# A graph layer with residual and layer norm: the beginning reordered, with edges on two queues and one full first chunk

## The edit

The edge lists: dst is loaded on SyncE's queue and src on ScalarE's, where both were on SyncE's. The partial chunk is now the one with the lowest edges, taken last, so that the first chunk taken is full, and group g is loaded after 2g+1 adds. SyncE issues four copies at the start instead of ten, and the other six behind or between the first loads of h and x; four copies can be under way instead of two. W2 and b2 are loaded, and W2 is split, later. The first aggregation, and the first add, stand before the check of the flag. Steps 0 and 1 hold other chunks in other slots: chunks 4 and 5 in step 0, chunks 6 to 9 in step 1, where it was 4 to 7 and 8 to 9. In step 0 the transposition and split of group 1 come two slots later. For the chunks outside the loops GpSimd no longer copies the column of indices before a gather or an add. The bounds of the flag are set for the new position of the partial chunk.

```diff
     n_chunks = -(-n_edges // P)
-    rows_low = 96
+    head = n_edges - (n_chunks - 1) * P
+    rows_low = 97
     rows_high = n_chunks - rows_low
-    tail = n_edges - (n_chunks - 1) * P
-    assert rows_low < rows_high <= P
+    assert rows_low < rows_high <= P and head < P
...
     lead_chunks, lead_blocks = 4, 10
+    first_blocks = 4
     n_blocks = n_nodes // gw + 1
...
         def column(chunk):
-            return bass.ds(n_chunks - 1 - chunk_no(chunk), 1)
+            first = n_chunks - 1 - chunk_no(chunk)
+            return slice(first, first + 1) if isinstance(first, int) else bass.ds(first, 1)
...
             if is_first(step):
-                return 0, lead_chunks + i
-            if i < 2 and (looped(step) or 1 <= step[1] <= last_chunk_step):
+                return (0, lead_chunks + i - 2) if i >= 2 else None
+            if not looped(step) and step[1] == 1:
+                return 0, 6 + i
+            if i < 2 and (looped(step) or step[1] <= last_chunk_step):
                 return step[0], 2 * step[1] + 6 + i
...
-            if is_first(step):
-                return 0, 6 + i
-            if i >= 2 and (looped(step) or 1 <= step[1] < last_chunk_step):
+            if not looped(step) and step[1] < 2:
+                return 0, 4 + 4 * step[1] + i
+            if i >= 2 and (looped(step) or step[1] < last_chunk_step):
                 return step[0], 2 * step[1] + 6 + i
             return None
...
+        def turn_in(step, i):
...
+            at = i - (2 if is_first(step) else 0)
+            return at if 0 <= at < 2 and group_exists(plus(step, 1)) else None
...
+        def lows_in(step, i):
...
+            if not group_exists(plus(step, 1)):
+                return ()
+            if is_first(step):
+                return (0, 1) if i == TPG - 1 else ()
+            return (i - 1,) if 1 <= i < 3 else ()
...
+        def load_edges(eng, array, rows, done, pads):
+            middle = head + (rows_low - 1) * P
+            eng.wait_ge(pads_set, pads)
+            eng.dma_start(rows[0:rows_high, 1, :], array[middle:n_edges].rearrange("(r e) -> r e", e=P)
+                          ).then_inc(done, 16)
+            eng.dma_start(rows[1:rows_low, 0, :], array[head:middle].rearrange("(r e) -> r e", e=P)
+                          ).then_inc(done, 16)
+            eng.dma_start(rows[0:1, 0, 0:head], array[0:head].rearrange("(r e) -> r e", e=head)).then_inc(done, 16)
...
         @block.sync
         def _(sp):
-            for array, rows, done in ((src, src_i, src_in), (dst, dst_i, dst_in)):
-                sp.wait_ge(pads_set, 1 if array is src else 2)
-                full = rows_low * P
-                sp.dma_start(rows[0:rows_low, 0, :], array[0:full].rearrange("(r e) -> r e", e=P)).then_inc(done, 16)
-                sp.dma_start(rows[0:rows_high - 1, 1, :],
-                             array[full:n_edges - tail].rearrange("(r e) -> r e", e=P)).then_inc(done, 16)
-                sp.dma_start(rows[rows_high - 1:rows_high, 1, 0:tail],
-                             array[n_edges - tail:n_edges].rearrange("(r e) -> r e", e=tail)).then_inc(done, 16)
...
-            def copy_block(j, parity, rows):
-                sp.dma_start(h_all[rows, :], x[rows, :]).then_inc(copied[parity], 16)
+            load_edges(sp, dst, dst_i, dst_in, 2)
...
-            for j in range(lead_blocks):
-                wait(sp, copied[j % 2], 16 * (j // 2))
-                copy_block(j, j % 2, block_rows(j) if j else slice(n_nodes - top_rows, n_nodes))
+            def copy_block(j, q, rows):
+                sp.dma_start(h_all[rows, :], x[rows, :]).then_inc(copied[q], 16)
...
+            def copy_early(j):
+                wait(sp, copied[j % 4], 16 * (j // 4))
+                copy_block(j, j % 4, block_rows(j) if j else slice(n_nodes - top_rows, n_nodes))
...
+            for j in range(first_blocks):
+                copy_early(j)
...
                 a, skip = group[1] % 2, skipped(group)
-                wait_apart(sp, (added, 16 * 2 * (number(group) + 1)), (turned, 2 * number(group) - 2))
+                chunks = n_chunks if not looped(group) and group[1] == last else 2 * number(group) + 1
+                wait_apart(sp, (added, 16 * chunks), (turned, 2 * number(group) - 2))
                 for c in range(kb_n):
...
+            copy_early(4)
+            load_h((0, 0))
+            copy_early(5)
+            copy_early(6)
             load_x((0, 0))
-            load_h((0, 0))
+            load_h((0, 1))
+            for j in range(7, lead_blocks):
+                copy_early(j)
             load_x((0, 1))
-            load_h((0, 1))
...
                         j = 2 * number(step) + lead_blocks + parity
-                        wait_apart(sp, (copied[parity], 16 * (number(step) + lead_blocks // 2)))
-                        copy_block(j, parity, block_rows(j))
+                        k = 2 * step[1] + lead_blocks + parity
+                        wait_apart(sp, (copied[k % 4], 16 * (step[0] + k // 4)))
+                        copy_block(j, k % 4, block_rows(j))
                 if not is_first(step) and step[1] != 1 and group_exists(step):
...
+            def wait_for_copies(chunk):
+                m, k = later(chunk, 3)
+                wait_apart(pool, *[(copied[q], 16 * (m + (k + 3 - q) // 4)) for q in range(4)])
...
+            def add_early(k):
+                wait_for_copies((0, k))
+                add_sums((0, k))
+                gather((0, k + n_nbr))
...
+            pool.wait_ge(puts_known, 1)
+            add_early(0)
...
             pool.wait_ge(flag_made, 2)
...
                 pool.nop()
...
-            pool.wait_ge(puts_known, 1)
...
-            def wait_for_copies(chunk):
-                blocks = later(chunk, 3)
-                wait_apart(pool, (copied[0], 16 * (2 * blocks[0] + (blocks[1] + 1) // 2)),
-                           (copied[1], 16 * (2 * blocks[0] + blocks[1] // 2)))
...
-            for k in range(lead_chunks):
-                wait_for_copies((0, k))
-                add_sums((0, k))
-                gather((0, k + n_nbr))
+            for k in range(1, lead_chunks):
+                add_early(k)
...
+            split_nbr_hi((0, 0))
+            split_nbr_hi((0, 1))
+            take_sums((0, 0))
+            act.dma_start(w_stage[1], w2.rearrange("(k p) n -> p k n", p=P)).then_inc(w_in[1], 16)
+            act.dma_start(b2_rows[:], b2.rearrange("(o n) -> o n", o=1).to_broadcast([P, d])
+                          ).then_inc(consts_in, 16)
             act.wait_ge(w_in[0], 64)
             nc.scalar.copy(w1_hi[:], w_stage[0]).then_inc(w_hi_done, 1)
-            for k in range(lead_chunks):
-                split_nbr_hi((0, k))
-                take_sums((0, k))
+            split_nbr_hi((0, 2))
+            take_sums((0, 1))
+            split_nbr_hi((0, 3))
+            take_sums((0, 2))
             act.wait_ge(eps_set, 1)
...
                 split_ht_hi((0, 0), b)
-            act.wait_ge(w_in[1], 16)
-            nc.scalar.copy(w2_hi[:], w_stage[1]).then_inc(w_hi_done, 1)
-            for k in range(lead_chunks, lead_chunks + 2):
-                split_nbr_hi((0, k))
+            take_sums((0, 3))
             act.wait_ge(consts_in, 32)
...
                         nc.scalar.copy(r_hi[a][:, i, skip:gw], relu_f[i % 2][:, skip:gw]).then_inc(r_hi_done, 1)
-                    if i < 2 and group_exists(plus(step, 1)):
-                        split_ht_hi(plus(step, 1), i)
+                    if is_first(step) and i == 1:
+                        act.wait_ge(w_in[1], 16)
+                        nc.scalar.copy(w2_hi[:], w_stage[1]).then_inc(w_hi_done, 1)
+                    if turn_in(step, i) is not None:
+                        split_ht_hi(plus(step, 1), turn_in(step, i))
                     if chunk_split_in(step, i) is not None:
...
-            for k in range(lead_chunks):
-                split_nbr_lo((0, k))
+            split_nbr_lo((0, 0))
+            dve.wait_ge(flag_made, 2)
+            misfits = dve.value_load(misfit_i[:], min_val=0, max_val=2 * n_edges)
+            with dve.If(misfits > 0):
+                sum_for_second()
+                dve.nop()
...
+            split_nbr_lo((0, 1))
             split_weights_lo(0, w1_hi, w1_lo)
+            split_nbr_lo((0, 2))
+            split_nbr_lo((0, 3))
             for b in range(2):
...
                 split_ht_lo((0, 0), b)
-            split_weights_lo(1, w2_hi, w2_lo)
-            for k in range(lead_chunks, lead_chunks + 2):
-                split_nbr_lo((0, k))
-            dve.wait_ge(consts_in, 32)
...
                                         ).then_inc(xb_done, 1)
-                    if i < 2 and group_exists(plus(step, 1)):
-                        turn(plus(step, 1), i)
+                    if turn_in(step, i) is not None and not is_first(step):
+                        turn(plus(step, 1), turn_in(step, i))
                     if group_exists(step):
...
```

(64 more changed lines are left out.)

## What the kernel has to compute

```python
agg = jax.ops.segment_sum(x[src], dst, num_segments=50000)
h   = x + agg
y   = relu(h @ W1 + b1) @ W2 + b2
out = layernorm(x + y, axis=-1, eps=1e-05)
```

## Baseline

| | before |
|---|---|
| median of 3 | 2364.79 us (2364.4 to 2366.61) |
| profiled execution, its own time | 2365.62 us |
| its span | 2363.9 us |
| PE busy | 2292.0 us (97%) |
| DVE busy | 1829.3 us (77%) |
| ACT busy | 1296.0 us (55%) |
| POOL busy | 669.0 us (28%) |
| DMA | 515.53 MB, mean 218 GB/s |

### Its profile

How to read it: one execution, slowest core, us unless ns; L and a number is a source line. 1 busy time by engine, 2 the same in 40 slices (tenths; PEclk the granted TensorE clock), 3 DMA queues, 4 the chain that set the end, 5 groups by cost and what they waited for, 6 DMA issues and landing times.

```text
span 2363.9 us, 39945 instructions
## 1 busy us (share of the span) xinstructions
PE 2292.0 (97%) x9796; PEld 1842.2 (78%) x9796; DVE 1829.3 (77%) x3564; ACT 1296.0 (55%) x2158; POOL 669.0 (28%) x792
## 2 busy tenths in 40 slices
PE   1799999999999999999999999999999999999999
PEld 0688888888888888888888888888888888888887
DVE  3587878777878788787878777878788787878776
ACT  1455555555555555555555555555555555555544
POOL 2323222222222232322323222323333222223210
PEclk9999999999999999999999999999999999999999
DMA  9899999999998989997777777786877777777762
GB/s 304 234 288 263 278 257 286 257 271 270 272 279 255 281 265 278 258 283 188 180 179 176 184 175 187 168 195 163 192 177 178 181 179 181 181 178 177 188 138 97
DMA packets 363628, 515.53 MB, mean 218 GB/s; under 512 B 22618, under 2 KB 223200, under 8 KB 362032
## 3 DMA queue, kind: packets, MB, share of 16 engines
q1 hardware_dynamic: 261664, 307.63, 50.0%
q0 software_dynamic: 43904, 102.79, 20.3%
q10 hardware_dynamic: 58032, 104.79, 12.1%
HBM read 361.34 MB, written 256.18 MB: 261 GB/s over the span
## 4 chain that ended last, share of the span: by engine, by line
PE 95%; DMA 3%; issue 1%; DVE 1%; ACT 0%; POOL 0%; SPq 0%; POOLq 0%; ACTq 0%; DVEq 0%
PE bank L764 46%; PE bank L750 46%; DMA h_all<-sums,put_now 2%; PE bank L735 2%; PE bank L736 2%; DMA nbr<-in_x_dram,src_now 0%; DMA dst_i<-in_dst_dram 0%; DVE ht_lo L639 0%; DVE nbr_lo L624 0%; DVE ht_f L632 0%; POOL put_now L367 0%; DVE bn_parts L661 0%; DVE y_mem L659 0%; ACT nbr_hi L441 0%; DVE r_lo L688 0%
## 5 line engine op out<-in xcount | busy, mean ns | idle before, releaser
L750 PE MATMUL bank<-ht_hi,w_hi 128*128 128x512 f32 (+1 forms) x1568 | 619.1, 395 | 22.5 <-DVE ht_lo L639 22.5
L750 PE MATMUL bank<-ht_lo,w_hi 128*128 128x512 f32 (+1 forms) x1568 | 621.4, 396 | 0.0
L750 PE MATMUL bank<-ht_hi,w_lo 128*128 128x512 f32 (+1 forms) x1568 | 620.6, 396 | 0.0
L764 PE MATMUL bank<-w_hi,r_lo 128*128 128x512 f32 x1564 | 619.9, 396 | 0.0
L764 PE MATMUL bank<-w_hi,r_hi 128*128 128x512 f32 x1564 | 619.0, 396 | 0.0
L764 PE MATMUL bank<-w_lo,r_hi 128*128 128x512 f32 x1564 | 618.8, 396 | 0.0
L475 ACT ACTIVATE relu_f<-bank,b_col 128x512 f32<-128x512 f32 (+1 forms) x392 | 269.4, 687 | 616.0 <-PE bank L750 615.9
L369 POOL DMA_INDIRECT h_all<-sums,put_now x196 | 343.5, 1753 | 495.9 <-ACT sums L447 406.4
L750 PEld LDWEIGHTS bank<-ht_hi,w_hi 128*128 128x128 f32 x1568 | 295.6, 189 | 95.3 <-issue 18.9
L750 PEld LDWEIGHTS bank<-ht_lo,w_hi 128*128 128x128 f32 x1568 | 295.3, 188 | 73.6
L750 PEld LDWEIGHTS bank<-ht_hi,w_lo 128*128 128x128 f32 x1568 | 295.6, 189 | 69.6
(11 more groups left out here) (82 smaller groups left out, 2078.4 us busy)
## 6 DMA issues: line engine op xcount, KB each, us to landing
out_dram<-o_mem ACTq DMA_DIRECT2D x390, 256.0 KB, 2.0
x_mem<-in_x_dram SPq DMA_DIRECT2D x97, 1024.0 KB, 5.8
h_blk<-h_all SPq DMA_DIRECT2D x388, 256.0 KB, 7.6
nbr<-in_x_dram,src_now POOLq DMA_INDIRECT x196, 5.0
h_all<-sums,put_now POOLq DMA_INDIRECT x196, 9.1
h_all<-in_x_dram SPq DMA_DIRECT2D x97, 11.4
y_mem<-in_L_gnn_W_dram ACTq DMA_DIRECT2D x4, 256.0 KB, 4.9
o_mem<-in_L_gnn_W_dram ACTq DMA_DIRECT2D x1, 1024.0 KB, 21.0
```

The lines of the kernel that those rows point to most:

```text
L750: ins = nc.tensor.matmul(l1_ps[f % 2][:, skip:gw], w[:, k, f * P:(f + 1) * P], h[:, k, skip:gw], start=(t == 0 and k == 0), stop=(t == 2 a ...
L764: ins = nc.tensor.matmul(l2_ps[i][:], r[:, k, i * P:(i + 1) * P], w[:, k, :], start=(t == 0 and k == 0), stop=(t == 2 and k == kb_n - 1))
```

## Timing with the edit

New time over old: 0.9982, so close to no change.

The changed kernel takes 2361.22 us (median of 20 runs, 2355.58 to 2366.55) against 2365.57 us for the kernel before on the same chips. The ratio is 0.9982, with a 95% interval of 0.9975 to 0.9988: 4 to 5 us faster (3 to 6 by the interval), where 24 were predicted. The span of the profiled execution is 2358.9 us, 5.0 us less than before. PE is busy 2292.9 us, as before (2292.0).

The account below looks back on a forecast made before the run. TensorE was taken to bound the body, a chain of loads and scatter-adds its start. 17.5 us off the first group plus one add of about 7 us gave 24 us: 2364.8 - 24 = 2341 us, range 2330 to 2356.

Parts of the forecast that it names:

- The run of steps is bound by TensorE, and the end does not change: Body and end: TensorE is busy without a gap from 150 to 250 us nearly to the end; step cost stays the same.
- The first load of h comes much earlier: Beginning, first group: shorter loads, gather and adds put the first h product near 43 us, 17.5 us earlier.
- The lead of the first group lasts to the third, and one more add of 7 us is saved on the way: Beginning, up to step 2: one more add of about 7 us leaves the way; start near 84 us instead of 107.77.
- the 17.5 us of the first group: Before the first h product: dst 1.5 us, gather 4, first add 2, one add fewer 9.05 and about 1 around it.
- A larger gain is barred by bandwidth: Beginning: 326 GB/s already flow in the first 20 us, and almost the same bytes have less time; limits gain beyond 24 us.
- The way to the other side, adds that wait for copies in all 44 copying steps: Copy stage: adds may wait for copies, 1 us stall in each step, giving 2385 us; slower by over 0.2%: chance 0.05.

## Review

### Why the prediction was wrong

The prediction was 2341 us, 24 us faster; measured were 4 to 5 us. Its direction held, its size did not.

- **The run of steps is bound by TensorE, and the end does not change: right.** From the start of group 3 to the end the kernel takes 2231.2 us before and 2231.9 us after the change, and 2231 to 2233 us in all seven experiments.
- **The first load of h comes much earlier: right.** Predicted was the first product with h near 43 us instead of 60.25; it came at 41.17. The total is right partly by luck, as its terms are not. The conversion of dst starts at 4.36 us instead of 9.30 (1.5 us were estimated, 4.9 measured). The first gather got no shorter: 12.9 us from 6.88 us on, against 11.44 before, where 4 us less were estimated. The first add, issued at 25.15 us instead of 28.51, takes 5.6 us instead of 10.29 (2 us less were estimated). h of group 0 is loaded after one add, at 30.99 us instead of 49.22.
- **The lead of the first group lasts to the third, and one more add of 7 us is saved on the way: wrong, and this is the step that failed.** The forecast added these 7 us to the 17.5 us of the first group and put step 2, layer 1 of the third group, at 84 us. It starts at 101.91 us. First, the 7 us count an add twice. From the load of h of group 0 to that of group 2 there are four adds before the change (the third to the sixth) and four after it (the second to the fifth); the add that is saved is already in the 17.5 us. Second, the four adds were taken to cost what they had cost. That way took 36.3 us before (49.22 to 85.53 us) and takes 47.9 us now (30.99 to 78.93 us), so that of 18.2 us of lead 6.6 us are left. The second to fourth adds take 13.12, 4.86 and 16.23 us: an add has no fixed price, since it shares the DMA engines with the copies and loads issued around it.
- **"A larger gain is barred by bandwidth": right word, wrong place.** Bandwidth bars this gain as well, and rows of the kernel before say so (length, busy times, PEclk, DMA share, GB/s):

```profile
0.00:60.25 60.25, 6.70 (x16) 2.99 (x17) 18.86 (x53) 10.76 (x13) 18.21 (x30) 1.00 0.92 298
0.00:107.80 107.80, 41.88 (x161) 32.40 (x161) 42.46 (x87) 32.47 (x49) 38.35 (x52) 0.97 0.90 264
...
10.00:30.00 20.00, 3.54 (x10) 1.67 (x10) 8.77 (x34) 2.67 (x4) 6.73 (x11) 1.00 0.97 366
```

By the start of step 2 it had moved 28.5 MB (107.8 us at 264 GB/s). To have that done at 84 us takes 339 GB/s. Single stretches of 20 us reach that (366 GB/s from 10 to 30 us), but the first 60.25 us held 298, and the fullest of the stretches of 84 us that start at 0, 5, 10 and so on to 35 us held 272. The changed kernel held 282 GB/s up to step 2, so it had moved 28.7 MB by then: practically the same bytes.

- **The way to the other side, adds that wait for copies in all 44 copying steps: did not come.** PE is busy without a gap from 150 to 2340 us in the changed kernel too.

The main cause of the small gain is that the beginning is bound by the DMA engines: group 3 starts when some 35 MB have moved, at 270 to 290 GB/s with a DMA share of 0.9 to 0.96, and the change leaves nearly all of them in place (36.1 MB before, 35.3 MB after). Two runs that changed only the bytes show it. With two 1 MB copies fewer done ahead, the kernel takes 2355.62 us (0.9949 of before, against 0.9982 for the change alone, some 8 us less); group 3 starts 10.8 us earlier, in an execution that was 4.9 us shorter than the median. With four copies more that nothing reads, it starts 16.1 us later and takes 2376.71 us (1.0038). Runs that moved the same bytes to other places gained nothing: with all ten copies issued at the start again, the first group starts 13.7 us later and group 3 only 0.5 us later (2361.74 us, 0.9992); with four copies and a load of x put off by some 10 us, the second group starts 8.0 us earlier and group 3 1.7 us later (2363.75 us, 0.9996), though in that run a lower TensorE clock has a part: PE is busy 4.3 us longer from group 2 to group 3.

The Trainium skill, "DMA: Bandwidth & Descriptors", section "Issuing engines are not separate DMA queues", says that DMAs issued by different engines run on the same 16 DMA engines and interleave. The traces agree: in the changed kernel an add issued by GpSimd takes 4.86 us while SyncE issues nothing, and 16.23 us beside 7 MB issued by SyncE.

What the 5 us at group 3 are made of is settled in part. With the second add before the first group (and one more before each) put back, group 3 starts 3.0 us later, at 130.0 us. The order of work holds a few us more: with group 1 transposed one slot earlier, group 3 starts at 123.9 us. Neither is apart from the changed kernel in the measured times (2365.06 us, 0.9989, and 2357.79 us, 0.9976; both intervals overlap that of 0.9982). The bytes alone also leave 3 to 4 us unexplained: moving the copies and the slot together cost 5.8 us at group 3, with 0.7 MB more moved by then. The trace of that run points to TensorE's clock: after waits of 11.31 and 4.08 us the granted clock is 0.81 from group 2 to group 3, and PE is busy for 28.77 us there, against 23.50 us at 1.00 in the changed kernel. No run held the clock apart from the order.

### What to carry to other kernels

Before a prologue is reordered, multiply: the bytes that must move before the steady run begins, over the rate that a long stretch has held. Here 28.5 MB over the 298 GB/s of the first 60 us give an estimate of 96 us; the 366 GB/s of the best 20 us would have given 78 us and hidden the limit. If the result is near the present start, a shorter chain only shifts the wait, and only bytes taken out of the prologue help; here two copies moved to the end of their stage, where DMA time is free, gave 6 to 8 us on top of the 4 to 5 us of the whole reordering. Measure a reordering at the third or fourth step and not at the first: here a lead of 19 us in the first group was 5 us at the end.

### What the runs showed of the hardware

- A scatter-add of 128 rows (256 KB) took 4.79 us when little else was queued, and 21.38 us when 11 MB of copies and loads had been issued on another queue in the 19 us before it.
- The load of W1, 1 MB issued from 2.67 us on ScalarE's queue, ended at 24.69 us with four copies in flight on SyncE's queue; before the change it was issued at 0.90 us, ahead of all copies, and had landed by 9.05 us. It cost little here: ScalarE waited 0.43 us for it, and TensorE first uses W1 at 41.17 us. The Trainium skill, "DMA: Bandwidth & Descriptors", section "Queues, rings and completion order", says that each DMA engine takes turns between its queue rows, packet by packet. By that a second queue would keep a share of its own beside the copies; the late landing of W1 shows that such a share can be thin, and the trace does not show how the turns went.
- A long wait of PE costs more than itself: after the 18.55 us of idle time the granted clock is 0.56 in the stretch 60 to 80 us, a mean of the two levels 1.2 and 2.4 GHz, and the first 12 products of group 1 take 4.82 us where 12 later ones take 2.80 us (both in the chain of waits).
